# Adding the first half's residual of a linear-attention stage with VectorE in PSUM instead of with an identity matmul

### What is the reference?

```python
def reference(x, ...):
    h = conv1d(x, w_eff)                       # 16 taps, 64 channels, 735 tokens left
    h = h + linear_attn(layernorm(h))          # the stage that the change touches
    h = h + ffn(layernorm(h))                  # a transformer block: attention and 8 experts

def linear_attn(x):                            # _L0_attn_ref
    q, k, v = split(x @ Wqkv + bqkv)
    M = where(i >= j, 0.99 ** (i - j), 0)
    scores = q @ k.T / sqrt(64)
    return (scores * M) @ v
```

### Which lines change?

For the first half the identity matmul is gone. The first matmuls of `linear_out(0)` open the accumulation themselves (`start=True`), and VectorE adds `cent1` to bank 0 in place once the last one of that half is done. ScalarE's square and VectorE's own scaling of that half wait for the add. The second half keeps its identity matmul.

```diff
@@ ScalarE
             for n in range(2):
-                act.wait_ge(lin_done, n + 1)
+                act.wait_ge(*((lin_done, 2) if n else (resid_added, 1)))
                 nc.scalar.activation(sq2[:, half(n)], bank(n)[:, 0:HALF], ACT.Square).then_inc(sq2_ready, 1)
@@ VectorE
             mask_p(1)
 
+            v.wait_ge(lin_done, 1)
+            nc.vector.tensor_tensor(bank(0)[:, 0:HALF], bank(0)[:, 0:HALF], cent1[:, half(0)], ALU.add).then_inc(resid_added, 1)
+
             v.wait_ge(attn_in, 16)
             for n in range(2):
                 v.wait_ge(rsn_ready, n + 1)
+                if n == 0:
+
+                    v.wait_ge(resid_added, 1)
                 nc.vector.scalar_tensor_tensor(out=xn2[:, half(n)], in0=bank(n)[:, 0:HALF], scalar=part["ln_w"][:, 0:1],
@@ TensorE
-            def carry_h(n):
+            def carry_h():
 
-                pe.wait_ge(cent1_ready, n + 1)
-                nc.tensor.matmul(bank(n)[:, 0:HALF], exact["eye"].bitcast(f32), cent1[:, half(n)], start=True, stop=False)
+                pe.wait_ge(cent1_ready, 2)
+                nc.tensor.matmul(bank(1)[:, 0:HALF], exact["eye"].bitcast(f32), cent1[:, half(1)], start=True, stop=False)
 
             def linear_out(n):
...
                 for c in range(PER_HALF):
                     for s in range(2):
                         nc.tensor.matmul(bank(n)[SIDES[s], CHUNK * c:CHUNK * c + CHUNK], v_tok[:, PER_HALF * n + c, 0:C],
-                                         p_lin[:, PER_HALF * n + c, CHUNK * s:CHUNK * s + CHUNK], start=False, stop=False)
+                                         p_lin[:, PER_HALF * n + c, CHUNK * s:CHUNK * s + CHUNK],
+                                         start=(n == 0 and c == 0), stop=False)
...
             local_scores(0)
             pe.wait_ge(exact_ready, 1)
-            carry_h(0)
-            carry_h(1)
+            carry_h()
             linear_qk(1)
```

More of the change, by code:

```diff
@@ L195, in audio_tower @@
                              "v_tok_ready"))
-        p_done, p_masked, state_done, state_ready, lin_done, mean_done, mean_ready = (
-            sem(n) for n in ("p_done", "p_masked", "state_done", "state_ready", "lin_done", "mean_done", "mean_ready"))
+        p_done, p_masked, state_done, state_ready, lin_done, resid_added, mean_done, mean_ready = (
+            sem(n) for n in ("p_done", "p_masked", "state_done", "state_ready", "lin_done", "resid_added", "mean_done", "mean_ready"))
         cent2_ready, sq2_ready, var2_done, ln2_done, rsn_ready, rsx_ready, xn2_ready, x2_ready = (
```

### What did one profiled run look like?

How to read it: one execution, slowest core, us unless ns; L and a number is a source line. 1 busy time by engine, 2 the same in 40 slices (tenths; PEclk the granted TensorE clock), 3 DMA queues, 4 the chain that set the end, 5 groups by cost and what they waited for, 6 DMA issues and landing times.

```text
span 71.4 us, 1504 instructions; the slowest of 8 cores (70.2 to 71.4 us)
## 1 busy us (share of the span) xinstructions
PE 65.1 (91%) x580; PEld 44.5 (62%) x580; DVE 35.8 (50%) x112; ACT 38.2 (53%) x88; POOL 11.1 (16%) x26
## 2 busy tenths in 40 slices
PE   3999999999999999896999999979999988999930
PEld 1337657767788759374476766637759735938910
DVE  4789940235524047856993903130227836767210
ACT  0977911437150597393078578653588999054000
POOL 6600015000000000000222070000000100568500
PEclk9999999999999999999999999999999999999999
DMA  0892969899200000000000000000000000000002
GB/s 1 240 136 50 246 148 248 196 301 312 111 0 0 0 9 0 0 5 0 0 0 0 0 9 0 0 0 0 0 9 0 0 0 0 0 0 0 0 0 53
DMA packets 2152, 3.71 MB, mean 52 GB/s; under 512 B 401, under 2 KB 1314, under 8 KB 2146
## 3 DMA queue, kind: packets, MB, share of 16 engines
q1 hardware_dynamic: 1778, 3.05, 16.6%
q10 hardware_dynamic: 368, 0.57, 3.1%
HBM read 3.53 MB, written 0.09 MB: 51 GB/s over the span
## 4 chain that ended last, share of the span: by engine, by line
PE 76%; DVE 11%; ACT 6%; issue 2%; DVEq 0%
PE psum L814 8%; PE psum L804 8%; PE psum L1230 5%; PE psum L1038 5%; PE psum L1055 4%; PE psum L1216 4%; PE psum L1011 3%; PE psum L827 3%; PE psum L855 2%; PE psum L846 2%; ACT q_t L464 2%; PE psum L1220 2%; PE psum L1041 2%; PE psum L867 2%; PE psum L894 2%
## 5 line engine op out<-in xcount | busy, mean ns | idle before, releaser
L694 DVE TENSOR_REDUCE neg_max<-psum 128x1 f32<-128x768 f32 (+2 forms) x8 | 7.3, 952 | 2.5 <-PE psum L1013 2.4
L507 ACT ACTIVATE probs<-psum 128x768 f32<-128x768 f32 x8 | 6.4, 811 | 2.5 <-PE psum L1041 1.6
L804 PE MATMUL psum<-idle 128*128 128x512 bf16 x13 | 5.7, 613 | 1.2 <-DVE idle L546 1.2
L814 PE MATMUL psum<-x_half,w_conv 128*64 128x192 f32 x64 | 6.3, 334 | 0.0
L1038 PE MATMUL psum<-q_t,k_t 128*128 128x256 f32 (+1 forms) x20 | 5.5, 368 | 0.0
L1011 PE MATMUL psum<-k_t,q_t 128*128 128x512 f32 (+1 forms) x16 | 4.8, 395 | 0.7 <-ACT k_t L466 0.6
L350 POOL CAST max_parts<-neg_max 128x2 bf16<-128x2 f32 (+1 forms) x4 | 0.8, 191 | 27.2 <-DVE neg_max L694 27.2
L814 PEld LDWEIGHTS psum<-x_half,w_conv 128*64 128x64 f32 x64 | 4.1, 136 | 1.1 <-issue 0.2
L748 DVE TENSOR_TENSOR hid<-psum,silu 128x368 f32<-128x368 f32 x8 | 4.0, 536 | 1.6 <-PE psum L1220 0.9
L531 ACT ACTIVATE silu<-psum 128x368 f32<-128x368 f32 x12 | 4.6, 496 | 0.0
L1198 PE MATMUL psum<-flat,w_t 64*128 64x368 f32 x24 | 4.5, 494 | 0.0
(11 more groups left out here) (167 smaller groups left out, 123.5 us busy)
## 6 DMA issues: line engine op xcount, KB each, us to landing
w_t<-in_w SPq DMA_DIRECT2D x3, 384.0 KB, 8.3
attn_t<-in_attn_c SPq DMA_DIRECT2D x1, 545.0 KB, 6.6
conv_t<-in_conv_c ACTq DMA_DIRECT2D x2, 256.0 KB, 4.1
x_half<-in_x_a SPq DMA_DIRECT2D x1, 200.0 KB, 4.8
x_half<-in_x_b SPq DMA_DIRECT2D x1, 200.0 KB, 2.5
out_t<-in_out_c SPq DMA_DIRECT2D x1, 200.0 KB, 7.0
norm_t<-in_norm_c SPq DMA_DIRECT2D x1, 196.0 KB, 2.6
decay_t<-in_decay_c SPq DMA_DIRECT2D x1, 192.0 KB, 4.3
```

What stands on the lines that cost most here:

```text
L507: nc.scalar.activation(probs[:, some, g], bank(first, first + 2).rearrange("p a t -> p (a t)")[:, 0:768], ACT.Exp).then_inc(probs_ready, 1)
L694: nc.vector.tensor_reduce(neg_max[:, i, heads[0]:heads[-1] + 1], src.rearrange("p (h t) -> p h t", t=w), AX.X, ALU.max, negate=True).then_ ...
L804: nc.tensor.matmul(bank(n), idle[:, 0:128], idle[:], start=True, stop=True)
L814: last = nc.tensor.matmul(bank(n)[SIDES[s], 0:HALF], w_conv[:, j, :], x_half[n][:, s, j:j + HALF], start=(j == 0), stop=(j == PAIRS - 1))
```

### How fast was the old version?

| | |
|---|---|
| time, median of 3 | 73.17 us (72.99 to 73.18) |
| the profiled execution's own time | 73.2 us |
| its span, slowest core | 71.4 us |
| spans of the eight cores | 70.2 to 71.4 us |
| TensorE matmuls busy | 65.1 us, 91% |
| ScalarE busy | 38.2 us, 53% |
| VectorE busy | 35.8 us, 50% |
| GpSimd busy | 11.1 us, 16% |
| chain that ended last, by engine | PE 76%, DVE 11%, ACT 6%, issue 2% |
| granted TensorE clock | 0.996 to 1.0 on all cores |

### What did the forecast say?

The prediction took TensorE to bound the linear stage: 73.17 us before, less 0.43 us for two removed passes, plus 0 for VectorE's add, gives 72.74 us. It forecast 72.75 us, range 72.5 to 73.05 us.

### Did it help?

Run time stayed within half a per cent, down by 0.48%.

The changed kernel takes 72.80 us (median of 13 runs, 72.59 to 72.95) against 73.12 us for the kernel before (13 runs, 72.99 to 73.30). The medians differ by 0.32 us. The ratio of the two kernels is 0.9952 with an interval of 0.9940 to 0.9963: 0.48% faster, which is 0.35 us of 73.12 us (0.27 to 0.44 us).

What follows compares the result with a forecast made beforehand.

Steps and rivals of the forecast that it cites:

- TensorE bounds the stage, so taking matmuls away there pays in full: Linear stage: waits from 12 us to 23.5 us run on TensorE alone, so its work there is paid in full.
- The saving is half of the group, 0.85 / 2 = 0.43 us: TensorE's four passes carrying both residuals take 0.85 us; the change removes two, so 0.43 us off the chain.
- The next matmul finds its inputs ready: Second half's query and key projection: input ready at 17.74 us, so it can start 0.43 us earlier, at 18.36 us.
- VectorE's add in the bank costs the path nothing: Behind the first half's last state matmul: 0.42 us add ends near 22.7 us, before ScalarE's square; path cost 0.
- The feared case: In-bank add and two handovers take about 1.9 us, making 73.4 us; chance of slower 0.06.
- The second half's square is the one on the path: ScalarE idles 0.66 us before the second half's square, taken as on the path, leaving room for a longer add.
- The rest of the chain is shifted whole: Behind ScalarE's squares: the remaining chain moves earlier unchanged, as the inputs are all in by then.

### Why was the prediction right, and which of its terms was off?

The forecast was 72.75 us in a range of 72.5 to 73.05 us, with faster as the likely side. The measured time is 72.80 us. That the two lie only 0.05 us apart is in part luck: the saving was forecast 0.10 us too large, and it was taken from 73.17 us (three executions), while thirteen executions put the kernel before at 73.12 us.

**TensorE bounds the stage, so taking matmuls away there pays in full: right.** This is the main cause of the gain, and a run shows it: with the removed identity matmul put back on TensorE, writing to a place that is overwritten next, and VectorE's add left in, the kernel took 73.18 us, a ratio of 0.9991 to the kernel before (0.9974 to 1.0008). The group of identity matmuls went back from 0.52 to 0.85 us in the chain of waits. So the 0.35 us of the result (0.27 to 0.44 us) are TensorE's time for one identity matmul of 192 fp32 columns, which is 0.33 us in the chain.

**The saving is half of the group, 0.85 / 2 = 0.43 us: mis-sized, it is 0.33 us.** The step that failed is the division. The two identity matmuls stand in the middle of TensorE's list, between the first half's local scores and the second half's projection. An fp32 matmul shows as two records, so their group has four, and its share in the chain is not four equal parts. The timeline of the kernel before, in narrow windows, has the starts of the matmul records:

```profile
17.87 0.43 PE L881 MATMUL psum<-cent,exact_t 128*128 128x192 f32 x1
...
18.14 0.65 PE L881 MATMUL psum<-cent,exact_t 128*128 128x192 f32 x3
...
18.30 0.49 PE L881 MATMUL psum<-cent,exact_t 128*128 128x192 f32 x2
...
18.72 0.43 PE L837 MATMUL psum<-xn,norm_t 64*128 64x192 f32 x2
```

The first record starts at 17.87, the second at 18.14, the third at 18.30 us; four of them at 0.16 us each would take 0.65 us, but the projection starts 0.85 us behind the first. The missing 0.2 us stand at the two ends of the group: 0.27 us from the first record to the second, and by the same counting 0.26 us from the last one, at 18.46 us, to the projection. The ends stay as long as one identity matmul stays, as the changed kernel shows, with 0.27 us between its two records and 0.26 us behind them:

```profile
17.64 0.43 PE L888 MATMUL psum<-cent,exact_t 128*128 128x192 f32 x1
...
17.91 0.33 PE L888 MATMUL psum<-cent,exact_t 128*128 128x192 f32 x1
18.17 0.43 PE L844 MATMUL psum<-xn,norm_t 64*128 64x192 f32 x2
```

Removing one of two takes two records out of the inside: 0.33 us. Three runs bear this out, in that each shows the price of the matmul to hang on its place. With a second identity matmul put back beside the one that is left, the first of the two took 0.52 us and the second 0.33 us. With no identity matmul at all the stage lost not only the 0.52 us but 0.61 us. With the remaining identity matmul moved behind another matmul on 128 rows and 128 columns, its group took 0.43 us, and the stage was 0.28 us shorter than in the changed kernel for the same work; 0.11 us of that stood in the local scores, where a projection record started ahead of the last local score record.

The Trainium skill, page "FP8 and Floating Point Precision", section "TensorE Precision Notes", says that a true fp32 matmul makes four passes through the array; by it, an estimate for 192 columns at one column per clock and the granted 2.4 GHz (clock 1.00 in these windows) is 4 x 192 / 2.4 = 320 ns. The trace agrees: 0.33 us for the identity matmul that stands inside the group. The Trainium skill's page "TensorEngine Tiling (Array Packing)", section "Key Properties", says that a change of tiling mode drains TensorE. The trace agrees in kind: the extra time stood where a group on 128 rows meets groups on 64 rows (0.27 us for the first record in place of 0.16 us, 0.26 us behind the last), and the projection on 64 rows went from 0.53 to 0.44 us once it followed a group on 64 rows. TensorE's weight loads show it too. Ahead of the projection they stood idle for 0.23 us behind the identity matmuls (first line, the kernel before), and not at all in the kernel without identity matmuls, where it follows the local scores (second line):

```profile
18.72 0.30 PEld L837 LDWEIGHTS psum<-xn,norm_t 64*128 64x128 f32 x4 [0.23 <-issue]
...
17.67 0.30 PEld L844 LDWEIGHTS psum<-xn,norm_t 64*128 64x128 f32 x4
```

It does not account for all: beside the variance matmul, of the same form, the identity matmul's two records still stood 0.23 us apart, and the weight loads show no such idle time where the second key and value projection (64 rows, 64 columns) follows the states (128 rows, 64 columns), at 20.06 us before. So why the ends cost extra is argued, with this evidence for and against; that they do, and by how much, is measured.

**The next matmul finds its inputs ready: right.** The projection of the second half started right behind the shorter group, at 18.24 us after 17.71 + 0.52 us. Its input was there at 17.51 us:

```profile
17.15 0.36 DVE L615 TENSOR_TENSOR xn<-cent,rs 128x192 f32<-128x192 f32 x1 [0.87 <-ACT rs L400]
```

**VectorE's add in the bank costs the path nothing: right.** It took 0.37 us (the forecast took 0.42 us from a similar operation), and it was over 0.10 us before ScalarE began the state copy that stands ahead of the square. With the add left out altogether the kernel took 72.86 us, and the stretch from the first projection to the last VectorE operation 52.94 us, against 52.90 us with it. The feared case, an in-bank add of 1.9 us beside TensorE's stream into other banks, did not come; in a kernel in which VectorE adds both residuals, each add took 0.37 us.

**The second half's square is the one on the path: wrong, without effect here.** The prediction took ScalarE's square of the second half as the next step of the path. The chain of waits goes from the last state matmul over TensorE's variance matmul of the first half (23.74 us, 0.54 us) to ScalarE's logarithm at 24.30 us. The second square ran beside that, was over at 23.79 + 0.33 = 24.12 us and had 0.18 us to spare. It mattered in the kernel in which VectorE adds both residuals: the second add, 0.37 us and a handover of 0.04 us behind the last state matmul, cost 0.26 us of those 0.41 us, and the kernel took 72.35 us.

**The rest of the chain is shifted whole: right.** From the second projection to the last VectorE operation it is 49.69 us before and 49.66 us after.

### What carries over to other kernels?

When a piece of TensorE's list is taken out, price it by the distance of the starts inside the group, not by the group's share divided by its count: in this kernel the ends of the group, where it meets matmuls that use the array in another shape, cost 0.2 us more than records inside it, and they go only with the last member. A small fp32 matmul between groups of another shape may be worth moving before it is replaced (0.28 us here), but the new place has its own price, to be read from a run. Work moved to an idle engine is free as far as the next engine in the line has something else to do first; read that from which operation stands ahead of the consumer, and on the path price only what exceeds the slack.

### What did the runs show of the hardware that was not expected?

One fp32 identity matmul of 128 rows, 128 columns and 192 moving columns cost 0.33, 0.43, 0.52 or 0.61 us of TensorE's time, by its place alone: 0.33 us behind a twin; 0.43 us between a group on 128 rows and one on 64; 0.52 us in its own share between groups on 64 rows, and 0.61 us together with what the projection behind it then took more.

Two executions of nearly the same program differ in when the convolution is through, by up to 1.2 us from core to core, and after that not at all: in the profile before, the stretch from the first projection to the end agrees within 0.02 us on all eight cores. A change of 0.3 us is seen better in that stretch than in the span.
